# Two softmax cores and a group norm: the maximum split on another engine, a root by another engine, and work placed later in the order

**Profile.** How to read it: one execution, slowest core, us unless ns; L and a number is a source line. 1 busy time by engine, 2 the same in 40 slices (tenths; PEclk the granted TensorE clock), 3 DMA queues, 4 the chain that set the end, 5 groups by cost and what they waited for, 6 DMA issues and landing times. The chain is left out here.

```text
span 3479.9 us, 53757 instructions
## 1 busy us (share of the span) xinstructions
PE 2768.3 (80%) x19330; PEld 2035.3 (58%) x19330; DVE 1541.0 (44%) x2957; ACT 1174.4 (34%) x2919; POOL 1052.8 (30%) x1329
## 2 busy tenths in 40 slices
PE   8577755999999997949999992776762767675998
PEld 4344434777777775849999991444542545453444
DVE  3365654555555552440000003666651545454555
ACT  2366631555555551002222212232321555450000
POOL 5322222333444432211111105567554212120000
PEclk9799987999999998959999996888885888786999
DMA  7755535111111114664555445556444452525110
GB/s 250 154 111 109 110 113 160 46 38 43 44 43 43 40 40 136 219 202 165 181 184 183 182 143 127 112 122 136 109 93 88 78 94 54 94 65 189 37 54 30
DMA packets 251625, 384.95 MB, mean 111 GB/s; under 512 B 30520, under 2 KB 188736, under 8 KB 245280
## 3 DMA queue, kind: packets, MB, share of 16 engines
q1 hardware_dynamic: 225744, 339.40, 36.9%
q10 hardware_dynamic: 19200, 25.17, 2.0%
q0 software_dynamic: 6480, 17.70, 1.8%
HBM read 267.94 MB, written 114.23 MB: 110 GB/s over the span
## 5 line engine op out<-in xcount | busy, mean ns | idle before, releaser
L1089 POOL TENSOR_TENSOR cross_probs<-cross_probs,cross_rsum 128x1024 f32<-128x1024 f32 x128 | 242.3, 1893 | 480.7 <-DVE cross_rsum L1066 480.7
L1957 PEld LDWEIGHTS moe_hT_ps<-moe_xgT,moe_w 128*128 128x128 f32 x2272 | 267.2, 193 | 5.5 <-issue 2.0
L1957 PE MATMUL moe_hT_ps<-moe_xgT,moe_w 128*128 128x128 f32 x2272 | 267.8, 277 | 1.4 <-ACT moe_xgT L2002 1.4
L1968 PE MATMUL moe_y_ps<-moe_w,moe_hT 128*128 x1136 | 257.0, 379 | 0.6 <-DVE moe_y L2137 0.6
L2137 DVE COPY moe_y<-moe_y_ps 128x256 f32<-128x256 f32 x71 | 30.1, 424 | 493.8 <-PE moe_y_ps L1968 493.8
L1012 ACT ACTIVATE cross_probs<-cross_s_ps,cross_nmax 128x256 f32<-128x256 f32 x512 | 235.2, 474 | 3.6 <-DVE cross_nmax L1060 3.6
L2250 PE MATMUL ffn_y_ps<-ffn_w,ffn_xt 128*128 128x512 f32 x512 | 231.6, 607 | 2.6 <-issue 2.5
L1968 PEld LDWEIGHTS moe_y_ps<-moe_w,moe_hT 128*128 128x128 f32 x1136 | 210.3, 190 | 26.7 <-issue 1.0
L2010 ACT ACTIVATE moe_hT<-moe_hT_ps 128x512 f32<-128x512 f32 x142 | 84.8, 597 | 406.6 <-PE moe_hT_ps L1957 406.6
L2036 POOL DMA_INDIRECT moe_xg<-scratch_x,moe_source x71 | 67.4, 949 | 429.8 <-PE moe_xT_ps L1946 427.4
L1060 DVE TENSOR_REDUCE cross_nmax<-cross_s_ps 128x2 f32<-128x512 f32 x256 | 164.8, 685 | 56.0 <-PE cross_s_ps L941 56.0
(11 more groups left out here) (252 smaller groups left out, 5785.9 us busy)
## 6 DMA issues: line engine op xcount, KB each, us to landing
moe_w<-in_w_T SPq DMA_DIRECT2D x79, 1024.0 KB, 4.9
scratch_cross_T<-cross_o_sb SPq DMA_DIRECT2D x128, 128.0 KB, 1.8
post_o<-scratch_cross_T SPq DMA_DIRECT2D x8, 2048.0 KB, 10.4
scratch_qk_parts<-qkv_parts SPq DMA_DIRECT2D x32, 384.0 KB, 2.6
scratch_x<-post_xo ACTq DMA_DIRECT2D x24, 512.0 KB, 3.4
scratch_rwkv_parts<-rwkv_parts SPq DMA_DIRECT2D x64, 192.0 KB, 3.1
scratch_y_sorted<-moe_y SPq DMA_DIRECT2D x71, 128.0 KB, 1.7
scratch_v_pad<-qkv_vp SPq DMA_DIRECT2D x8, 1024.0 KB, 5.5
```

Of the source, the lines that this page charges most:

```text
L1089: nc.gpsimd.tensor_tensor(probs[:, p % 2], probs[:, p % 2], rsum[:, p % 2].unsqueeze(2).broadcast_to([P, 4, S]), ALU.mult)\
L1957: mm = nc.tensor.matmul(hT_ps[:, j % 2, c, f * P:(f + 1) * P], w1[:, j % W1_BUFS, k, (4 * c + f) * P:(4 * c + f + 1) * P], xgT[:, j % 2, k ...
L1968: mm = nc.tensor.matmul(y_ps[:, 0:D], hT[:, j % 2, f], w2[:, ds(e, 1), f].rearrange("p a n -> p (a n)"), start=(f == 0), stop=(f == NF - 1))
```

**Timings so far.**

- median of three runs: 3474.78 us (3470.72 to 3478.58)
- profiled execution, its own time: 3481.65 us
- span of the profile: 3479.9 us
- busy: TensorE (PE), VectorE (DVE), ScalarE (ACT), GpSimd (POOL): 80%, 44%, 34%, 30%
- split of the maximum, self core: first and last start: 136.0 to 462.5 us
- split of the maximum, window core: first and last start: 2684.2 to 2684.4 and 3097.2 to 3097.5 us
- the power in the RWKV group norm: first and last start: 2245.4 to 2605.7 us

**Computes.**

```python
x = _layernorm(x + _L0_attn_ref(x, ...))            # 16 heads of 16: softmax(q k^T / 4) v
x = _layernorm(x + _L0_xattn_ref(x, ctx_1024, ctx_1024, ...))
x = _layernorm(x + _L0_ffn_ref(x, ...))
x = _layernorm(x + _L1_attn_ref(x, ...))            # RWKV
x = _layernorm(x + _L1_xattn_ref(x, ctx_1024, ctx_1024))   # window of 128, 16 heads of 16
x = _layernorm(x + _L1_ffn_ref(x, ...))

# in _L1_attn_ref, for every token and head (16 channels)
mean = y.mean(axis=-1, keepdims=True)
var = y.var(axis=-1, keepdims=True)
yn = (y - mean) / jnp.sqrt(var + EPS)
yn = yn * ln_w + ln_b
out = yn * g @ Wo.T
```

**Modification.** In both cores VectorE splits the maximum that it has just taken, in place of GpSimd. `turn_out` and `turn_back`, and the division between them, come one pair later in the order, and there are four buffers of turned outputs instead of two. In the window core the context rows of the next two batches are spread in the second batch of a group (pair 3) instead of the first (pair 5). In RWKV the power of -0.5 on 128x64 values by GpSimd becomes a scale-and-add on VectorE, a square root on ScalarE, a reciprocal on VectorE and one Newton step in four operations on GpSimd.

```diff
-        o_norm = ph.sb("o_norm", [P, 2, S])
+        o_norm = ph.sb("o_norm", [P, 4, S])
...
-        stored = [ph.sem(f"stored{s}") for s in range(2)]
+        stored = [ph.sem(f"stored{s}") for s in range(4)]
...
-                                     o_norm[32 * c:32 * c + DH, j % 2]).then_inc(stored[j % 2], 16)
+                                     o_norm[32 * c:32 * c + DH, j]).then_inc(stored[j], 16)
...
                 nc.vector.tensor_reduce(nmax[:, p % 2], s_ps[:, p % 2].rearrange("p a b n -> p (a b) n"),
                                         axis=AX.X, op=ALU.max, negate=True).then_inc(max_done, 1)
+                dve.wait_ge(max_done, n)
+                nc.vector.tensor_copy(mparts[:, p % 2, :, 0], nmax[:, p % 2]).then_inc(hi_done, 1)
+                dve.wait_ge(hi_done, n)
+                nc.vector.tensor_tensor(mparts[:, p % 2, :, 1], nmax[:, p % 2], mparts[:, p % 2, :, 0],
+                                        ALU.subtract).then_inc(mparts_done, 1)
...
             def turn_back(i, s, j):
                 n = i * (2 * QUADS) + (s * QUADS + j)
-                dve.wait_ge(stored[j % 2], (i * QUADS + s * QUADS // 2 + j // 2) * 64 + 64)
+                j = j % QUADS
+                if n >= QUADS:
+                    dve.wait_ge(stored[j], n // QUADS * 64)
                 dve.wait_ge(scaled, n + 1)
-                nc.vector.transpose(o_norm[:, j % 2], o_scaled[:, j % 2]).then_inc(o_ready, 1)
+                nc.vector.transpose(o_norm[:, j], o_scaled[:, j % 2]).then_inc(o_ready, 1)
 
             def body(i, s, first, last):
                 for p in range(PAIRS):
                     if not (last and p >= PAIRS - 2):
                         maximum(i * (2 * PAIRS) + (s * PAIRS + p + 3), p)
-                    if p >= 2 or not first:
-                        (turn_back if p % 2 else turn_out)(i, s, p // 2 - 1)
+                    quad = (i * 2 + s) * QUADS + (p + 1) // 2 - 2
+                    if quad >= 0:
+                        (turn_out if p % 2 else turn_back)(i, s, (p + 1) // 2 - 2)
...
-            def split_maximum(n, buf):
-
-                wait_apart(pool, max_done, n, ones_set, 1)
-                nc.gpsimd.tensor_copy(mparts[:, buf, :, 0], nmax[:, buf]).then_inc(hi_done, 1)
-                pool.wait_ge(hi_done, n)
-                nc.gpsimd.tensor_tensor(mparts[:, buf, :, 1], nmax[:, buf], mparts[:, buf, :, 0],
-                                        ALU.subtract).then_inc(mparts_done, 1)
...
                 for p in range(PAIRS):
-                    if not (last and p >= PAIRS - 2):
-                        split_maximum(i * (2 * PAIRS) + (s * PAIRS + p + 3), p % 2)
-                    if p % 2 == 0 and (p or not first):
-                        norm(p // 2 - 1)
-                    if v_rows is not None and s == 0 and p == 5 and i + 1 < B // 2:
+                    if p % 2 and (p >= 3 or not first):
+                        norm((p - 3) // 2)
+                    if v_rows is not None and s == 1 and p == 3 and i + 1 < B // 2:
                         spread(i + 1)
...
+                    dve.wait_ge(sqs_done, d + 1)
+                    nc.vector.tensor_scalar(gvar[:], sqs[:], 1.0 / DH, GN_EPS, ALU.mult, ALU.add).then_inc(gvar_done, 1)
+                if s == 4 and ok(d):
+                    dve.wait_ge(groot_done, d + 1)
+                    nc.vector.reciprocal(grstd[:], groot[:]).then_inc(grecip_done, 1)
...
+                if s == 3 and ok(d):
+                    act.wait_ge(gvar_done, d + 1)
+                    nc.scalar.activation(groot[:], gvar[:], ACT.Sqrt).then_inc(groot_done, 1)
...
-                if s == 3 and ok(d):
-                    pool.wait_ge(sqs_done, d + 1)
-                    nc.gpsimd.tensor_scalar(gvar[:], sqs[:], 1.0 / DH, GN_EPS, ALU.mult, ALU.add).then_inc(gpow, 1)
-                    pool.wait_ge(gpow, 2 * d + 1)
-                    if d:
-                        pool.wait_ge(yn_done, d)
-                    nc.gpsimd.tensor_tensor(grstd[:], gvar[:], power[:], ALU.pow).then_inc(gpow, 1)
+                if s == 4 and ok(d):
+                    pool.wait_ge(grecip_done, d + 1)
+                    nc.gpsimd.tensor_tensor(newton[:], grstd[:], grstd[:], ALU.mult).then_inc(newton_step, 1)
+                    pool.wait_ge(newton_step, 3 * d + 1)
+                    nc.gpsimd.tensor_tensor(newton[:], newton[:], gvar[:], ALU.mult).then_inc(newton_step, 1)
+                    pool.wait_ge(newton_step, 3 * d + 2)
+                    nc.gpsimd.tensor_scalar(newton[:], newton[:], -0.5, 1.5, ALU.mult, ALU.add).then_inc(newton_step, 1)
+                    pool.wait_ge(newton_step, 3 * d + 3)
+                    nc.gpsimd.tensor_tensor(grstd[:], grstd[:], newton[:], ALU.mult).then_inc(grstd_done, 1)
```

More of the change, by code:

```diff
@@ L334, in _ @@
         def _(sp):
-            for s in range(2):
-                sp.sem_inc(stored[s], 64)
             def load_rows(g):
@@ L360, in _ @@
                         sp.dma_start(out_T[h * DH:(h + 1) * DH, n * S:(n + 1) * S],
-                                     o_norm[32 * c:32 * c + DH, j % 2]).then_inc(stored[j % 2], 16)
-            for s in range(2):
-                sp.wait_ge(stored[s], B * QUADS // 2 * 64 + 64)
+                                     o_norm[32 * c:32 * c + DH, j]).then_inc(stored[j], 16)
+            for j in range(QUADS):
+                sp.wait_ge(stored[j], B * 64)
         @block.tensor
@@ L488, in body @@
                         maximum(i * (2 * PAIRS) + (s * PAIRS + p + 3), p)
-                    if p >= 2 or not first:
-                        (turn_back if p % 2 else turn_out)(i, s, p // 2 - 1)
+                    quad = (i * 2 + s) * QUADS + (p + 1) // 2 - 2
+                    if quad >= 0:
+                        (turn_out if p % 2 else turn_back)(i, s, (p + 1) // 2 - 2)
                 if last:
+                    turn_back(i, s, QUADS - 2)
                     turn_out(i, s, QUADS - 1)
@@ L542, in _ @@
                 spread(0)
-            split_maximum(1, 0)
-            split_maximum(2, 1)
             for n in range(B):
@@ L1124, in phase_rwkv @@
         lb = ph.sb("lb", [P, KD])
-        power = ph.sb("power", [P, TPB * H])
+        power = ph.sb("power", [P, TPB])
         pos = ph.sb("pos", [P, 2, NT], I32)
@@ L1155, in phase_rwkv @@
         grstd = ph.sb("grstd", [P, TPB * H])
+        groot = ph.sb("groot", [P, TPB * H])
+        newton = ph.sb("newton", [P, TPB * H])
         stats3 = ph.sb("stats3", [P, TPB, 6])
@@ L1202, in phase_rwkv @@
         sqs_done = ph.sem("sqs_done")
-        gpow = ph.sem("gpow")
+        gvar_done = ph.sem("gvar_done")
+        groot_done = ph.sem("groot_done")
+        grecip_done = ph.sem("grecip_done")
+        newton_step = ph.sem("newton_step")
+        grstd_done = ph.sem("grstd_done")
         yn_done = ph.sem("yn_done")
@@ L1562, in _ @@
                 if s == 5 and ok(d):
-                    dve.wait_ge(gpow, 2 * d + 2)
+                    dve.wait_ge(grstd_done, d + 1)
                     dve.wait_ge(work_free[bank("dc", d, 1)], uses("dc", d, 1))
@@ L1714, in scales @@
                 pool.wait_ge(pow_done, 2 * g + 1)
-                nc.gpsimd.tensor_tensor(rstd[:], rstd[:], power[:, 0:TPB], ALU.pow).then_inc(pow_done, 1)
+                nc.gpsimd.tensor_tensor(rstd[:], rstd[:], power[:], ALU.pow).then_inc(pow_done, 1)
                 pool.wait_ge(pow_done, 2 * g + 2)
```

**Effect.** New time over old: 0.9645, so faster.

The changed kernel takes 3351.49 us (median of four runs, 3343.22 to 3355.09) against 3472.75 us before, a ratio of 0.9645 with a 95% interval of 0.9623 to 0.9667. The profiled execution spans 3353.1 us; before it was 3479.9 us.

The account below looks back on a forecast made before the run. The prediction took in-order engines that stand waiting, not one busy engine, as the limit, and summed three waits: 3475 - 80 (window core) - 35 (self core) - 50 (RWKV) = 3310 us, range 3240 to 3390.

Parts of the forecast that it names:

- 80 us off the window core: Window core: GpSimd's six waits before the spread, 101.0 us together, cost about 15 us each; the change takes 80 us off.
- 35 off the self core: Self core: four buffers remove nearly all of VectorE's 53.3 us wait for stores; with added operations costing little, 35 us off.
- 50 off RWKV: RWKV: GpSimd's power, 10.58 us in each of eight groups, gives way to about 3 us of short operations; 50 us off.
- the split's move to VectorE: Window core: lifting the maximum off GpSimd keeps it from queuing behind the copy; counted within the 80 us.
- a remaining wait would hold back only an output: Window core: with the maximum off GpSimd, a remaining wait before the spread delays only an output that has slack.
- the two operations: Self core: VectorE gains two tiny operations a pair, about 0.17 us each, some 0.4 us a pair with gaps; costs little.
- The function tables: RWKV: ScalarE may have to exchange its function table for the root; no price could be given from the rows.

**Why the prediction was right and where it was wrong.**

The forecast was 3310 us, as 80 us off the window core, 35 off the self core and 50 off RWKV; the kernel took 3351.5 us, within the range of 3240 to 3390. It was faster by 121 us where 165 had been forecast. Of the 44 us that are missing, 30 lie in one term, the self core's; the range, 150 us wide, covered that miss.

**The main cause of the gain is the later spread of the context rows.** In the window core GpSimd stood still six times, 101.0 us in all, for rows that land 17.9 us after their load is issued; the later place cut that to 16.3 us, and the stage from 413.3 to 327.3 us. With the spread alone put back the window core took 393.6 us and the kernel 3419.6, so its place is worth 68 of the 121 us. The forecast of 80 us, from matmuls in a stretch with and without such a wait, is close to the 86 measured, but in part by luck: with two output buffers in place of four the same stage gained only 52.6 us (360.7 in place of 413.3), and the forecast had put the buffers down to the self core.

**The forecast was wrong to count the split's move to VectorE as part of that gain.** It said that a remaining wait would hold back only an output, since the maximum no longer queues behind the copy. That is so only for a short wait. With the spread put back and the split left on VectorE, GpSimd's waits of up to 19.7 us reached the maxima all the same (TensorE waited 76.9 us for them, 110.2 before), by way of VectorE's turn of the undivided output. And with the split put back on GpSimd alone the kernel took 3343.3 us, no longer than the 3351.5 of the whole change.

**The self core's 35 us was the term that failed: it gave 4.9.** The step was: VectorE waits 53.3 us for stores, four buffers remove the wait, so most of it comes off. The wait did go, to nothing, and so did VectorE's 60.3 us for copied outputs, which the later turns were to remove (2.1 us are left). But the stores were late because 4.2 MB of loads for the next group stood ahead of them and kept the transfer engines about full for some 25 of a group's 41 us, and TensorE needs those loads. So the wait passed to TensorE, 36.2 us for the values' load. With the loads put one quad of stores earlier in the queue, and nothing else, that wait fell to 8.3 us and the self core from 321.5 to 286.3 us. That these are 35 us again is a coincidence: this gain came with the loads' place, on top of the four buffers, and whether it needs them was not tried. The rest of the step held: the two operations take 172 and 166 ns (forecast 0.17 us each), and the time for two pairs while nothing was late, read once in each kernel from one turn of the maximum to the one two pairs on, got shorter, from 4.50 us (302.72 to 307.22) to 4.29 us (301.99 to 306.28).

**The four buffers pay in the window core, which the forecast had not seen.** With two buffers and the rest of the change the self core took 323.5 us, almost the same, but the window core 360.7 in place of 327.3, with 56.3 us of VectorE's waits for stores that the kernel before did not have. As I read it, the stop for the spread had hidden them, since VectorE turned nothing while the loads ran. The 66 us that the spread put back costs this stage and the 33 of the buffers do not add up to its 86, as each is measured with the other in place.

**RWKV's 50 us measured 45.** The step was that the power gives way to short operations. With the power put back alone the kernel took 3398.0 us and the stage 463.0 us in place of 416.2. The power held GpSimd for 10.58 us, and the next group's scales queued behind it. Freed of it, TensorE's wait for the normalised rows fell by 37.7 us and that for the group norm's product by 19.4 (27.2 to 7.8), but its wait for the gated rows, also a product of GpSimd, rose by 18.3 (18.9 to 37.2): a third of that gain was given back on the same engine, where gathers and another product stand ahead of that one in program order, as they did before. The function tables, which the forecast left without a price, took ScalarE 13 loads more (15 in RWKV, 14 of them in these two rows, against 2 before):

```profile
L1657 ACT ACT_TABLE_LOAD x7 | 9.0, 1283 | 0.1
L1652 ACT ACT_TABLE_LOAD x7 | 9.0, 1283 | 0.1
```

Most of the loads before the root lie in time that ScalarE would have waited through anyhow: after six of the seven it still stands idle, for 2.26 to 3.30 us, until VectorE's sums arrive. In the group at 2393 us the load behind the root is followed by 0.55 us of idle time too; but in the group at 2497 us neither load is followed by any. That fits the 18.0 us of loads costing little; it was not tried alone. The Trainium skill, page "ScalarE: Activation LUTs", section "What ACT_TABLE_LOAD costs", states about 1283 ns for a load, and the trace has 1283. The Trainium skill adds there a drain of about 1380 ns for each switch; the trace has no such time, as in the group at 2497 us ScalarE ends the work before its load, loads, and starts the root with gaps of 0.02 us or less.

**Open.** The later turns were not tried apart from the rest, nor was the later spread tried alone on the kernel before. Whether the split is faster on GpSimd than on VectorE is open too: the two differ by 8 us, with overlapping intervals. The untouched last stage took 9.2 us longer in the changed kernel's profile than before (277.8 and 268.6 us), at a lower granted clock and with no cause found; five variants of the change with the same code there gave 271.5 to 280.6 us.

**What to carry to other kernels.**

When an engine waits for a store, look at what the store stands behind in its queue: if that is a load that another engine will need, more buffers only pass the wait on, and the load has to start earlier. A copy that must wait for a transfer belongs at the point of an in-order engine's program where the transfer has landed, with the landing time read from the trace; moving the urgent work to another engine helps little while that engine waits for the first one (with the copy left early and all else changed, the window core gained 20 of its 86 us). The Trainium skill, page "Perfetto Trace Analysis", section "Optimization Strategy", says that a gap that keeps repeating on the engine that should be saturated can mean too few buffers. In this case that was true of the window core (33 us longer with two buffers in place of four) and not of the self core (2 us), though VectorE's waits for stores were of like size in both (56.3 and 47.3 us).

**What the runs showed of the hardware.**

A wait of TensorE cost more than its own length. After the 4.63 us for the values' load the granted clock was 0.50, the lower level of 1.2 GHz, from 248 to 252 us, and 0.78 from 252 to 256; four products of the scores took 1.01 us in place of 0.60. The 12 us before and the 12 us with the wait (length, then busy us and number of instructions of TensorE's products, its weight loads, VectorE, ScalarE and GpSimd, granted clock, share of the transfer engines, GB/s):

```profile
232.00:244.00 12.00, 10.48 (x114) 5.95 (x114) 10.70 (x26) 9.99 (x20) 1.85 (x3) 1.00 0.98 169
244.00:256.00 12.00, 6.85 (x51) 3.70 (x50) 5.51 (x13) 5.37 (x11) 0.62 (x1) 0.72 0.40 111
```

From 244 to 256 us TensorE got 51 matmuls done, which at the 114 in the 12 us before take 5.4 us, so about 6.6 us were lost for a wait of 4.63 (an estimate from these rows). This fits what the loads put earlier brought: the self core got 35 us shorter where TensorE's wait itself shrank by only 27.9.

A power on GpSimd takes 10.58 us for 64 values a partition (kernel before) and about 1.04 us for 4 (means of 1037 to 1045 ns in three stages of the changed kernel); a multiplication of the same 64 takes 0.29 or 0.32 us.
